# Re-placing GpSimd passes, scatters, norm applies and rank fills in a fused decoder layer

## What was changed

1. Ramp: the 16 "placing" passes and the two memsets of `ones_column` leave the ends of slots 2 to 10 and follow given pieces of slots 1, 2, 4, 5 and 6.
2. Context RMS: the mean square of a normalised token is computed on GpSimd as variance times rstd twice; ScalarE's squares with accumulation go.
3. Scatters: at steps 16 and 17 of group 2 two each instead of four; steps 1, 4, 5 and 7 of group 3 get one each.
4. Rank fills: TensorE fills "rank" and "base" after the values of the step; "pick" of the last group goes from step 10 to 12, "gates" to 13, "b2" to 14.
5. Tail: the last two combines and the statistics of group 2 come earlier; all applies come at the end, on ScalarE (bias and scale) except two tiles of group 3, which VectorE keeps.

```diff
+        PLACING_AFTER = {(1, "e1"): (0,), (1, "sum1"): (1, 2, 3, 4), (2, "em"): (5, 6), (2, "e1"): (7, 8), (2, "sum1"): (9, 10, 11, 12),
+                         (4, "sum2"): (13,), (5, "sum2"): (14,), (6, "sum2"): (15,)}
...
-        BESIDE_LAST = {**BESIDE_RANKED, 10: "pick"}
+        BESIDE_LAST = {1: "squares", 2: "root", 3: "scale", 4: "turn", 5: "logits", 6: "router", 7: "choose",
+                       8: "rank", 9: "base", 12: "pick", 13: "gates", 14: "b2"}
...
-                         DENSE_K + 26: 6, DENSE_K + 29: 7, DENSE_K + 31: 8}
-        STATS_AFTER = {DENSE_K + 15: 0, DENSE_K + 24: 1}
-        APPLY_AFTER = {DENSE_K + 18: 0, DENSE_K + 27: 1}
-        SCATTER_AT = {(2, 10): 2, (2, 11): 1, (2, 12): 2, (2, 13): 1, (2, 14): 2, (2, 15): 1, (2, 16): 4, (2, 17): 4,
-                      (3, 0): 1, (3, 2): 1, (3, 3): 1, (3, 6): 1, (3, 8): 2, (3, 9): 1,
+                         DENSE_K + 26: 6, DENSE_K + 28: 7, DENSE_K + 30: 8}
+        STATS_AFTER = {DENSE_K + 15: 0, DENSE_K + 24: 1, DENSE_K + 30: 2}
+        SCATTER_AT = {(2, 10): 2, (2, 11): 1, (2, 12): 2, (2, 13): 1, (2, 14): 2, (2, 15): 1, (2, 16): 2, (2, 17): 2,
+                      (3, 0): 1, (3, 1): 1, (3, 2): 1, (3, 3): 1, (3, 4): 1, (3, 5): 1, (3, 6): 1, (3, 7): 1, (3, 8): 2, (3, 9): 1,
                       (3, 10): 2, (3, 11): 2, (3, 12): 2, (3, 13): 1, (3, 14): 1, (3, 15): 1, (3, 16): 3}
...
             def cross_rms(b):
-                pool.wait_ge(x_ss, b + 1)
-                pool.tensor_tensor(ssm[:, 0, c], ss[:, 0, c], inv_d[:, c], ALU.mult).then_inc(x_rm, 1)
+                pool.wait_ge(x_ap, b + 1)
+                pool.tensor_tensor(ssm[:, 0, c], mv[:, g, i:i + 2, 1], rstd[:, g, i:i + 2], ALU.mult).then_inc(x_rm, 1)
+                pool.wait_ge(x_rm, 4 * b + 1)
+                pool.tensor_tensor(ssm[:, 0, c], ssm[:, 0, c], rstd[:, g, i:i + 2], ALU.mult).then_inc(x_rm, 1)
...
+                    if (s, what) == (1, "e1"):
+                        ones_column()
+                    for i in PLACING_AFTER.get((s, what), ()):
+                        placing(i)
                     for c in POOL_AHEAD.get((s, what), ()):
                         context_step(c)
-                if s == 2:
-                    ones_column()
-                if 3 <= s < 11:
-                    placing(2 * s - 6)
-                    placing(2 * s - 5)
...
+            def last_root(i, g):
+                pool.wait_ge(s_mv, NG + i + 1)
+                pool.tensor_tensor(mneg[:, g, :], zero_m[:, 0:TPG], mv[:, g, :, 0], ALU.subtract)
+                pool.tensor_tensor(ve[:, g, :], mv[:, g, :, 1], eps_o[:, 0:TPG], ALU.add).then_inc(s_ve, 1)
+                pool.wait_ge(s_ve, NG + i + 1)
+                pool.tensor_tensor(rstd[:, g, :], ve[:, g, :], mhalf[:, 0:TPG], ALU.pow).then_inc(s_rs, 1)
+                pool.wait_ge(s_rs, NG + 2 * i + 1)
+                pool.tensor_tensor(mneg[:, g, :], mneg[:, g, :], rstd[:, g, :], ALU.mult).then_inc(s_rs, 1)
...
-            def cross_squares(b):
-                act.wait_ge(x_ap, b + 1)
-                if b:
-                    act.wait_ge(x_ss, b)
-                for i in range(2):
-                    last = act.activation(sq2[:, i, :], res[:, 2 * b + i, :], ACT.Square, accum_out=ss[:, 0, 2 * b + i:2 * b + i + 1])
-                last.then_inc(x_ss, 1)
...
+            def last_apply(i, g, tiles):
+                act.wait_ge(s_rs, NG + 2 * i + 2)
+                for q in tiles:
+                    n = g * TPG + q
+                    last = act.activation(res[:, n, :], res[:, n, :], ACT.Identity, bias=mneg[:, g, q:q + 1],
+                                          scale=rstd[:, g, q:q + 1])
+                last.then_inc(s_nt, 1)
+
+            for i, g in enumerate(NORMS):
+                last_apply(i, g, range(TPG) if i < 3 else range(2, TPG))
...
-                if k in APPLY_AFTER:
-                    last_apply(APPLY_AFTER[k], APPLY_AFTER[k])
-            dve.wait_ge(g_c, 9)
-            last_stats(2, 2)
             dve.wait_ge(m_a, len(STEPS))
             last_stats(3, 3)
-            last_apply(2, 2)
-            last_apply(3, 3)
+            dve.wait_ge(s_rs, NG + 2 * 3 + 1)
+            for q in range(2):
+                n = 3 * TPG + q
+                last = nc.vector.tensor_scalar(res[:, n, :], res[:, n, :], mv[:, 3, q, 0:1], rstd[:, 3, q:q + 1],
+                                               ALU.subtract, ALU.mult)
+            last.then_inc(x_ap, 1)
...
                     for step in steps:
-                        if step[0] not in ("half", "out"):
+                        if step[0] not in ("half", "out", "rank", "base"):
                             fill_spare(g, step, following)
                     if 2 <= u < SU + 2:
                         values(u - 2)
                     for step in steps:
-                        if step[0] == "out":
+                        if step[0] in ("out", "rank", "base"):
                             fill_spare(g, step, following)
```

More of the change, by code:

```diff
@@ L123, in program @@
         rstd = sb("rstd", [128, NG, TPG])
+        mneg = sb("mneg", [128, NG, TPG])
+        zero_m = sb("zero_m", [128, TPG])
         ntok = sb("ntok", [128, NG, TPG, D])
@@ L334, in program @@
         x_rs = sem("cross_var_eps_then_rstd_ready")
-        x_ap = sem("cross_normalised")
-        x_ss = sem("cross_square_sums_done")
+        x_ap = sem("tokens_normalised")
         x_rm = sem("cross_rms_steps_done")
@@ L699, in _ @@
                 sp.wait_ge(s_nt, NG + i + 1)
+                if i == 3:
+                    sp.wait_ge(x_ap, B + 1)
                 sp.dma_start(ov[:, g * TPG:(g + 1) * TPG, :], res[:, g * TPG:(g + 1) * TPG, :]).then_inc(s_out, 16)
@@ L708, in _ @@
             pool.memset(eps_o[:, :], 1e-5).then_inc(s_const, 1)
+            pool.memset(zero_m[:, :], 0.0)
             pool.memset(inv_d[:, :], 1.0 / D).then_inc(s_const, 1)
@@ L771, in cross_rms @@
                 c = slice(2 * b, 2 * b + 2)
-                pool.wait_ge(x_ss, b + 1)
-                pool.tensor_tensor(ssm[:, 0, c], ss[:, 0, c], inv_d[:, c], ALU.mult).then_inc(x_rm, 1)
-                pool.wait_ge(x_rm, 3 * b + 1)
+                g, i = b // 2, b % 2 * 2
+                pool.wait_ge(x_ap, b + 1)
+                pool.tensor_tensor(ssm[:, 0, c], mv[:, g, i:i + 2, 1], rstd[:, g, i:i + 2], ALU.mult).then_inc(x_rm, 1)
+                pool.wait_ge(x_rm, 4 * b + 1)
+                pool.tensor_tensor(ssm[:, 0, c], ssm[:, 0, c], rstd[:, g, i:i + 2], ALU.mult).then_inc(x_rm, 1)
+                pool.wait_ge(x_rm, 4 * b + 2)
                 pool.tensor_tensor(sse[:, 0, c], ssm[:, 0, c], eps_o[:, c], ALU.add).then_inc(x_rm, 1)
-                pool.wait_ge(x_rm, 3 * b + 2)
+                pool.wait_ge(x_rm, 4 * b + 3)
                 pool.tensor_tensor(rms[:, 0, c], sse[:, 0, c], mhalf[:, c], ALU.pow).then_inc(x_rm, 1)
-                pool.wait_ge(x_rm, 3 * b + 3)
+                pool.wait_ge(x_rm, 4 * b + 4)
                 pool.tensor_tensor(xnr[:, c, :], res[:, c, :], rms[:, 0, c].unsqueeze(2).to_broadcast([128, 2, D]), ALU.mult)\
@@ L1005, in _ @@
                     gather(g, j)
[L1006 to L1012, removed]
+            last_root(0, 0)
+            for j in range(3):
+                gather(2, j)
+            for i, g in enumerate(NORMS[1:]):
+                last_root(i + 1, g)
         @block.scalar
@@ L1105, in context_step @@
                                    ACT.Copy).then_inc(x_raw, 1)
-                if u == 1 and 0 <= b - 2 < B - 1:
-                    cross_squares(b - 2)
             for s in range(SLOTS):
@@ L1241, in self_attention @@
                         read_fill(what, b, *spare_place(g, ("tail", what, b)))
-                    if first_group(g) and u == 11:
-                        cross_squares(B - 1)
                     v = u - 2
@@ L1781, in last_stats @@
                 last.then_inc(s_mv, 1)
[L1783 to L1789, removed]
             for k in range(1, len(STEPS)):
```

## The computation

```python
for i in range(4):                                  # sub-layer 1
    Q, K = elu(x @ Wq[i] + bq[i]) + 1, elu(x @ Wk[i] + bk[i]) + 1
    V = Q * sum(K * v) / (Q * sum(K) + 1e-6)
    x = ln(gelu(gelu(V @ Wo[i] + bo[i])) + x) * s1 + b1
    x = ln(gelu(gelu(x @ W1[i] + b1) @ W2[i] + b2) + x) * s2 + b2
x = layernorm(x0 + x)
x = layernorm(x + cross_attention(x, ctx, ctx, mask))  # sub-layer 2
xn = x / sqrt(mean(x * x) + 1e-5) * gamma1          # sub-layer 3
attn_out = causal_attention(rope(q), rope(k), v) @ o_w + o_b + xn
an = rmsnorm(attn_out, gamma2)
topv, topi = top_k(softmax(an @ router_w + router_b), 3)
ffn = shared(an) + sum_of_3_experts(an, topv, topi) + an + attn_out
out = layernorm(x + ffn)
```

## Where the time went without the edit

| | |
|---|---|
| time, median of 3 runs | 885.65 us (882.37 to 888.53) |
| profiled execution | 888.63 us |
| its span | 886.9 us |
| TensorE clock granted, mean | 0.968 |
| PE busy | 805.9 us (91%) |
| DVE busy | 690.3 us (78%) |
| ACT busy | 571.8 us (64%) |
| POOL busy | 558.6 us (63%) |
| chain that ended last | PE 49%, POOL 19%, DVE 14%, ACT 11%, issue 6% |

### One profiled run, no edit

How to read it: one execution, slowest core, us unless ns; L and a number is a source line. 1 busy time by engine, 2 the same in 40 slices (tenths; PEclk the granted TensorE clock), 3 DMA queues, 4 the chain that set the end, 5 groups by cost and what they waited for, 6 DMA issues and landing times.

```text
span 886.9 us, 17409 instructions
## 1 busy us (share of the span) xinstructions
PE 805.9 (91%) x5325; PEld 531.3 (60%) x5325; DVE 690.3 (78%) x2508; ACT 571.8 (64%) x1462; POOL 558.6 (63%) x621
## 2 busy tenths in 40 slices
PE   5899999999779999999989999999999798989994
PEld 2344444444456666666646676667667465889773
DVE  4778888887678988888968858986995785474797
ACT  3577778776469999999746646655654556354331
POOL 4598889887662222223467758764788887663673
PEclk9899999999959999999999999999999999999997
DMA  8300000000015011100122222221233135355221
GB/s 239 111 1 1 1 1 0 1 0 1 0 43 143 14 55 55 37 2 2 44 53 72 62 60 50 53 68 43 60 78 81 48 93 173 102 179 149 52 63 48
DMA packets 57851, 51.88 MB, mean 58 GB/s; under 512 B 11586, under 2 KB 43042, under 8 KB 57762
## 3 DMA queue, kind: packets, MB, share of 16 engines
q1 hardware_dynamic: 55394, 46.05, 18.9%
q0 software_dynamic: 2304, 4.72, 1.9%
q10 hardware_dynamic: 64, 0.02, 0.0%
HBM read 21.66 MB, written 12.32 MB: 38 GB/s over the span
## 4 chain that ended last, share of the span: by engine, by line
PE 49%; POOL 19%; DVE 14%; ACT 11%; issue 6%; ACTq 0%; POOLq 0%; DVEq 0%
PE psum L1974 5%; PE psum L2000 5%; PE psum L2321 4%; ACT area L1082 4%; PE psum L2299 4%; PE psum L1941 3%; POOL rT L732 3%; POOL rstd L738 3%; POOL area L844 3%; PE psum L2263 3%; PE psum L2282 3%; DVE area L1422 3%; PE psum L2185 3%; PE psum L1981 2%; PE psum L1958 2%
## 5 line engine op out<-in xcount | busy, mean ns | idle before, releaser
L936 POOL TENSOR_TENSOR area<-area,rinv 128x512 f32<-128x512 f32 x64 | 94.2, 1471 | 68.0 <-DVE rinv L1739 67.7
L1231 ACT ACTIVATE area<-area,negmax 128x128 f32<-128x128 f32 (+1 forms) x256 | 112.7, 443 | 20.4 <-DVE negmax L1422 20.1
L1410 DVE SCALAR_TENSOR_TENSOR area<-psum,ccol,cs 128x512 f32<-128x512 f32 x128 | 89.5, 740 | 26.2 <-PE psum L1974 26.0
L1082 ACT ACTIVATE area<-area,negmax 128x256 f32<-128x256 f32 x256 | 109.3, 514 | 0.2
L1422 DVE CUSTOM_DVE_ANT_0 area<-psum,area 128x256 f32<-128x256 f32 x256 | 93.2, 420 | 13.9 <-PE psum L1926 13.5
L1422 DVE CUSTOM_DVE_ANT_0 area<-psum,maskc 128x128 f32<-128x128 f32 (+1 forms) x256 | 75.8, 352 | 14.6 <-PE psum L2000 14.6
L1941 PE MATMUL psum<-ident,area 128*128 128x128 f32 x512 | 70.6, 278 | 9.8 <-DVE area L1462 7.3
L1974 PE MATMUL psum<-area,qkw 128*128 128x512 f32 x128 | 73.4, 655 | 5.0 <-DVE area L1410 3.1
L1221 ACT ACTIVATE area<-psum 128x512 f32<-128x512 f32 x32 | 19.1, 597 | 76.7 <-PE psum L2321 76.6
L1941 PEld LDWEIGHTS psum<-ident,area 128*128 128x128 f32 x512 | 56.7, 142 | 19.1 <-issue 12.5
L2299 PEld LDWEIGHTS psum<-ident,area 128*128 128x128 f32 x384 | 45.8, 144 | 36.0 <-issue 26.9
(11 more groups left out here) (301 smaller groups left out, 2101.4 us busy)
## 6 DMA issues: line engine op xcount, KB each, us to landing
area<-area SPq DMA_DIRECT2D x256, 64.0 KB
slot_out<-area SPq DMA_DIRECT2D x17, 256.0 KB, 2.3
area<-slot_in SPq DMA_DIRECT2D x8, 512.0 KB, 4.0
slot_in<-gate SPq DMA_DIRECT2D x5, 768.0 KB, 4.5
area<-in_L_ffn_re_w SPq DMA_DIRECT2D x14, 256.0 KB
area<-in_mask_BxSxS_ik SPq DMA_DIRECT2D x8, 256.0 KB, 3.7
area<-in_L_attn_W SPq DMA_DIRECT2D x5, 256.0 KB, 6.3
area<-in_x SPq DMA_DIRECT2D x4, 256.0 KB, 3.4
```

Of the source, the lines that this page charges most:

```text
L936: pool.tensor_tensor(p4, p4, rinv[:, u % 4, 0:4].unsqueeze(2).to_broadcast([128, 4, w]), ALU.mult)\
L1082: last = act.activation(P[:, n % 4, r, mm, :], P[:, n % 4, r, mm, :], ACT.Exp, bias=negmax[:, n % 4, r, mm:mm + 1], scale=-1.0)
L1231: last = act.activation(Pc[:, u % 4, r, mm, 0:w], Pc[:, u % 4, r, mm, 0:w], ACT.Exp, bias=negmax[:, u % 4, r, mm:mm + 1], scale=-1.0, accu ...
L1410: last = nc.vector.scalar_tensor_tensor(rp[:, w, j, :].rearrange("p (b n) -> p b n", b=2), src.rearrange("p (b n) -> p b n", b=2), ccol[:, ...
```

## Expected

The prediction took the kernel to be bound by TensorE outside three stretches of the path, and summed 3.5 + 3.0 + 2.0 + 2.5 = 11 us off 885.65 us to forecast 875 us, range 868 to 883 us.

## Timing with the edit

Faster: a run takes 1.1% less time than it did.

The changed kernel takes 877.71 us (median of 6 runs, 876.43 to 877.94), the kernel before 886.5 us in the same series (882.37 to 888.66): ratio 0.9892, 95% interval 0.9877 to 0.9907, that is 8.8 us less, where 11 us had been predicted for a kernel of 885.65 us.

What follows compares the result with a forecast made beforehand.

Steps and rivals of the forecast that it cites:

- a faster ramp: Ramp, from the third slot on: eight slots give back 2.8 us, the large memset 1.1 us; taken together as 3.5 us.
- fewer scatters in a row at the last group boundary: Last group boundary: four fewer scatters bring the normalising pass 5.0 us forward, 2.0 us is taken back, net 3.0 us.
- fills that no longer hold TensorE: Rank, base and pick fills no longer hold TensorE before ready values: an estimated 2 us over two groups.
- a shorter tail: Tail: earlier statistics, applies on ScalarE and two tiles left to VectorE take about 2.5 us off.
- zero for the squares: Context RMS: ScalarE's dropped squares lie off the path, so they are worth zero.
- 2.0 us back: Last group, steps 1, 4, 5 and 7: the four scatters return where GpSimd has almost no idle, costing 2.0 us.
- The prediction's way to the other side: Last group's first half: GpSimd sets the pace, scatters return in full, rank-fill waits only move on; about 886 us.

## Review

### Why the direction was right, and the sum only by errors that cancel

The prediction summed a faster ramp (3.5 us), fewer scatters in a row at the last group boundary (3.0 us net), fills that no longer hold TensorE (2.0 us) and a shorter tail (2.5 us) to 11 us, with zero for the squares that ScalarE no longer computes. Measured were 8.8 us between the medians and 10.7 us between the two traces.

- **The main causes of the gain are the ramp and ScalarE's dropped squares; the ramp was sized well.** By the traces the ramp is the largest part, with 3.9 of the 10.7 us against the forecast 3.5 us, and the squares come to 1.7 us without the clock. With the moved placing passes and memsets as the only change the kernel took 883.11 us against 886.87 us (ratio 0.9956), with the squares left out as the only change 882.69 us, so by the medians, 3.8 and 4.2 us, the two cannot be ranked. A slot of the post-norm blocks was 13.07 us with two placing passes of 1.05 us together and is 12.79 us without: the next wait, 0.70 us for ScalarE, takes most of each pass up. Eight slots times 0.28 us are 2.2 us, the memsets gave the rest of 3.9 to 4.2 us.
- **The zero for the context RMS was the step that failed outright.** The prediction put ScalarE off the path and had read no row for it; its 64% busy are a mean over the span. In the cross attention ScalarE stood on the chain: the squares cost four instructions of 0.58 us together, in a row with ScalarE's other pieces. With this part as the only change the ratio was 0.9957 (interval 0.994 to 0.9975). In the traces 1.7 us of it come from the cross attention and the one pair of squares in the first self-attention group. Another 1.0 us came at that group's start in five of six traces without the squares, where TensorE's clock stayed at full speed (granted 1.00 from 444 to 476), while it fell to 0.57 to 0.69 over a stretch of 4 us in the sixth and in both traces with squares. That the missing squares kept the clock up is not shown.
- **The scatters' net of 3.0 us was 0.6 us, since "2.0 us back" was too little.** Four fewer in a row did bring the last group's first pass 4.9 us forward, as computed (nine stand in that row, not eight, but four is what left it). The prediction itself had read that GpSimd has almost no idle in the steps to which they return, and a scatter in a full queue cost its whole 1.2 us: those of steps 1, 4 and 5 took 3.6 us (the changed kernel's trace was ahead by 11.22 us and then by 9.99 us, by 10.00 us and then by 7.60 us), and a wait of the second pass for VectorE's sums most of the rest. With the old scatter table alone put back, the kernel took 877.01 us, no more than the changed one's 877.71 us. With the scatters of steps 4 and 5 moved to the group's end, 2.1 of their 2.4 us stayed until step 6, and the next wait for VectorE took more than half of that. So a start 5 us earlier is worth only what the full queue and the wait next in line leave.
- **Fills: 2.0 us forecast, 2.8 us in the trace, but by the clock more than by TensorE's waits.** The prediction said that the rank, base and pick fills would no longer hold TensorE before ready values. From the last group's step 9 to its end TensorE was idle for 8.8 us before and 8.4 us after; the other 2.4 of the 2.8 us are busy time, most of it with one fall of the clock fewer. With rank and base fills ahead of the values again the ratio was 0.9894, the same as the change's 0.9892; TensorE stood 2.63 us before the first rank matmul instead of 2.05 us, so the new order saves 0.6 us there, which the time does not show. With the pick fill back at step 10 the kernel took 879.99 us against 886.87 us (ratio 0.9929). TensorE then stood 2.19 us before the pick, but in the changed kernel it waits almost as long in pieces for GpSimd: 0.5 of the 2.3 us by which the two traces differ in the last group's second half are idle time. Most of the rest goes with a second fall of the clock, to 0.65 granted over a stretch of 4 us. Without any fall there, and with the pick at step 10, the trace with the context RMS alone gained 3.0 us on the one of before, which has two: an estimated 1.5 us a fall. The prediction's way to the other side, that the waits only move on to the next one, is what TensorE's waits did; that the term came out near its number all the same is luck. Whether the wait before the pick makes a second fall more likely stays open; that all five runs with the pick back were slower speaks for it. The Trainium skill, in "TensorE: Matmul & The Clock Gate", Part 1: The HAM clock gate, says that a hardware block sets the clock to 1.2 or 2.4 GHz by how busy the engine has been. The trace with the pick back agrees so far that from 704 to 764 us each of its two falls follows a wait of TensorE of about 2 us, but the one with the context RMS alone shows 1.00 there throughout, after waits of 1.85 and 1.50 us.
- **The tail's 2.5 us were 0.3 us.** From TensorE's last matmul to the last statistics 5.5 us became 4.9 us: the combine and the statistics that were to run early still stand in VectorE's queue between the last two sums. From the statistics to the last apply 2.6 us became 2.7 us: applying two tiles on ScalarE (0.88 us) waits for one more small GpSimd product, where before VectorE's eight tiles in a row (2.38 us) ran partly beside GpSimd's root. From the last apply to the end of the span 5.1 us became 5.3 us. The tail was not tried alone; every trace with the new tail shows 0.3 to 0.4 us, both with the old one under 0.05 us, between TensorE's end and the end of the span.

Two terms came out 4.6 us too large together, and the one left out was worth 2.7 us, 1.0 us of it with the clock. So the direction rests on the ramp, which was read rightly; that the whole sum came near is luck.

### What to carry to other kernels

Ask for the chain of waits of each stage before calling an engine's work free: an engine with 64% of the span can be the chain of one stage. Taking a piece off a full queue gives back the piece less the idle that shows in the same queue without it, and putting it into another full queue costs it whole, here 1.2 us for each of three scatters. Bringing one pass forward gives back what the next wait leaves; read that next wait's idle time first. A fill that needs another engine's result costs its wait less the work that can stand ahead of it. After moving it to a step in which the result is there, sum TensorE's idle time over the whole stretch: here one wait of 2.19 us became four shorter ones, and 0.2 us were saved.

### What the runs showed of the hardware

TensorE's granted clock differs from execution to execution of the same instructions in the same order, and this is large against such gains: the kernel before alone spread from 882.0 us (mean granted clock 0.978) to 888.56 us (0.968) in 24 runs. From 704 to 764 us, in the last group, its trace shows two falls, each after about 2 us in which TensorE stood still (1.84 and 2.24 us):

```profile
728.00:732.00 4.00, 4.00 (x35) 2.62 (x34) 1.32 (x7) 0.96 (x4) 3.59 (x3) 0.68 0.73 211
...
736.00:740.00 4.00, 3.05 (x18) 2.21 (x20) 1.20 (x7) 2.30 (x10) 3.51 (x3) 0.68 0.37 111
```

The kernel with the context RMS alone has the same instructions there and shows 1.00 in every stretch of 4 us from 704 to 764; TensorE stood 1.85 us before its first rank matmul and 1.50 us before its pick. In the changed kernel with two scatters moved to that group's end the clock fell, to 0.60 from 720 to 724, after a wait of 1.11 us. So the length of the last wait alone does not tell whether the clock falls. The trace with the context RMS alone won 4.4 us in that group with nothing changed in it. So what a single trace gains in a stretch is a gain of the change only if the clock rows of both traces agree there, or if the time of several runs bears it out.
